# Second routing, experts and output of a two-layer transformer block merged into one stage, with attention outputs kept on the chip

### What is the reference?

```python
x = x + xattn0(layernorm(x), ctx)               # 16 heads of 16
x = x + moe0(layernorm(x))                      # 64 experts, top 4
x = x + xattn1(layernorm(x), ctx)               # 16 heads of 64; its last step is o @ w_o (1024 -> 256)
x = x + ffn1(layernorm(x))

def ffn1(x):
    r = x.reshape(2048, 256)
    a = layer_norm(r, attn_nw, attn_nb)
    g = softmax(a @ wg); e = argmax(g)          # 8 experts, top 1, capacity 256: later tokens are dropped
    moe = g[e] * (gelu(a @ inter_w[e] + inter_b[e]) @ output_w[e] + output_b[e])   # 256 -> 1024 -> 256
    mlp = gelu(a @ res_inter_w + res_inter_b) @ res_output_w + res_output_b        # 256 -> 1024 -> 256
    c = softmax(a @ res_coef)                   # two columns
    return mlp * c[:, :1] + moe * c[:, 1:] + r
```

### What was edited?

Attention outputs stay in SBUF in four buffers `o1`, one a batch, and the dense MLP's weights are loaded during the attention. Routing and experts become one block, `tail_stage`. TensorE's order of the batches changes: three products first, then the parts of the batches interleaved. The expert's weights go into the `o1` buffers as these come free, four experts deep. The residual-plus-MLP rows, with two more columns (the gate's weight and the token's number), are scattered to the experts' slots in DRAM (`xb1`), and are also stored straight to the output. Each expert loads its rows of `xb1`; VectorE adds bias, weight and base, and GpSimd scatters the final rows to the output by token number. `y1`, the gathers, `base` and the last sum over all tokens are gone. `xb1` is filled ahead with a number out of bounds, so that empty slots are not written. The residual of batches 0 and 3 stays in SBUF.

```diff
-        blank = st.sb("blank", [P, 1024])
-        blanks = [d["xe0_blocks"][i] for i in range(E0 * CAP0 // 512)] + [d["xe1_blocks"][i] for i in range(E1 * CAP1 // 512)]
+        blank, skipped = st.sb("blank", [P, 4 * D]), st.sb("skipped", [P, 4 * XW])
+        blanks = ([(d["xe0_blocks"][i], blank) for i in range(E0 * CAP0 // 512)] +
+                  [(d["xe1_blocks"][i], blank) for i in range(E1 * CAP1 // 512)] +
+                  [(d["xb1_blocks"][i], skipped) for i in range(E1 * CAP1 // 512)])
...
-                sp.wait_ge(s["added"], 1)
-                sp.dma_start(d["x2"][0].rearrange("(t p) f -> p t f", p=P), x4[:, :, :]).then_inc(s["x_saved"], 16)
-                sp.wait_ge(s["x_saved"], 16)
...
-        o_n = [st.sb(f"o_n{i}", [P, S]) for i in range(4)]
-        rows = st.sb("rows", [P, R, D])
+        o1, rows = c["o1"], c["o1"][B - 1].rearrange("p k (a f) -> p (k a) f", f=D)
...
+                sp.dma_start(c["w1"][:, :, :], io["L1_ffn_res_inter_w"].rearrange("(k p) f -> p k f", p=P)).then_inc(s["next_in"], 16)
+                sp.dma_start(c["w2"][:, :, :], io["L1_ffn_res_output_w"].rearrange("(k p) f -> p k f", p=P)).then_inc(s["next_in"], 16)
...
-                        if pair >= 4:
-                            act.wait_ge(s_saved[pair % 4], 16 * (pair // 4))
-                        nc.scalar.copy(o_n[pair % 4][:, :], ps_o[:, :]).then_inc(s["o_copied"], 1)
+                        b, p = divmod(pair, 2 * QUADS)
+                        if b == B - 1 and p == 0:
+                            act.wait_ge(s["added"], B - 1)
+                        nc.scalar.copy(o1[b][:, p, :], ps_o[:, :]).then_inc(s["o_copied"], 1)
...
+        x2 = [c["x2_first"], st.sb("x21", [P, NT, D]), st.sb("x22", [P, NT, D]), c["mask"][:, :, 0:D]]
+        xn, xT = c["mask"][:, :, D:2 * D], c["xT"][0]
+        x3 = c["xT"][1].rearrange("p k (h f) -> p (k h) f", f=D)
+        a = [st.sb(f"a{i}", [P, NT, D]) for i in range(B)]
+        base = [st.sb(f"base{i}", [P, NT, XW]) for i in range(B)]
+        mlp, hT = st.sb("mlp", [P, NT, D]), st.sb("hT", [P, KI, S])
...
+        e_w1 = [c["o1"][i][:, 0:4, :].rearrange("p (k a) s -> p k (a s)", k=KD) for i in range(DEPTH)]
+        e_w2 = [c["o1"][i][:, 4:8, :].rearrange("p k (a f) -> p (k a) f", f=D) for i in range(DEPTH)]
...
+                for e in range(DEPTH):
+                    sp.wait_ge(s["product"], 2 * e + 2)
+                    load_w(e)
+                for b in range(B - 1):
+                    save_base(b)
+                sp.wait_ge(s["rows_out"], 16 * NT * B)
+                load_rows(0)
+                load_rows(1)
+                save_base(B - 1)
+                sp.wait_ge(s["bases_out"], 16 * NT * B)
+                load_bases(0)
+                load_bases(1)
+                for e in range(E1):
+                    if e + 2 < E1:
+                        sp.wait_ge(s["turned1"], e + 1)
+                        load_rows(e + 2)
+                    if e + DEPTH < E1:
+                        sp.wait_ge(s["y"], HALVES * (e + 1))
+                        load_w(e + DEPTH)
+                    if e + 2 < E1:
+                        sp.wait_ge(s["y_out"], HALVES * (e + 1))
+                        load_bases(e + 2)
+                sp.wait_ge(s["base_saved"], 16 * B)
...
+                for b in range(B):
+                    nc.gpsimd.iota(base[b][:, :, D + 1], pattern=[[P, NT]], base=b * S, channel_multiplier=1,
+                                   allow_small_or_imprecise_dtypes=True).then_inc(s["tokens"], 1)
+                pool.wait_ge(s["tokens"], B)
                 for b in range(B):
                     pool.wait_ge(s["placed"], b + 1)
+                    nc.gpsimd.tensor_tensor(r.slot_skip[:, :], r.slot[:, :], r.skip[:, :], ALU.add).then_inc(s["slots_free"], 1)
+                    pool.wait_ge(s["slots_free"], b + 1)
+                    nc.gpsimd.tensor_copy(slot_write[:, b, :], r.slot_skip[:, :]).then_inc(s["slots_made"], 1)
+                    pool.wait_ge(s["slots_made"], b + 1)
+                    for t in range(NT):
+                        nc.gpsimd.indirect_dma_start(out=d["xe1"], out_offset=bass.IndirectOffsetOnAxis(ap=slot_write[:, b, t:t + 1], axis=0),
+                                                     in_=a[b][:, t, :], in_offset=None, bounds_check=E1 * CAP1 - 1,
+                                                     oob_is_err=False).then_inc(s["rows_out"], 16)
+                    pool.wait_ge(s["m_out"], 2 * b + 2)
+                    for t in range(NT):
+                        nc.gpsimd.indirect_dma_start(out=d["xb1"], out_offset=bass.IndirectOffsetOnAxis(ap=slot_write[:, b, t:t + 1], axis=0),
+                                                     in_=base[b][:, t, :], in_offset=None, bounds_check=E1 * CAP1 - 1,
+                                                     oob_is_err=False).then_inc(s["bases_out"], 16)
+                pool.wait_ge(s["base_saved"], 16 * B)
+                for e in range(E1):
+                    for h in range(HALVES):
+                        i = HALVES * e + h
+                        pool.wait_ge(s["y_out"], i + 1)
+                        nc.gpsimd.indirect_dma_start(out=out_rows, out_offset=bass.IndirectOffsetOnAxis(ap=token[e % 2][:, h:h + 1], axis=0),
+                                                     in_=final[i % 4][:, :], in_offset=None, bounds_check=N - 1,
+                                                     oob_is_err=False).then_inc(s_final[i % 4], 16)
+                for i in range(4):
+                    pool.wait_ge(s_final[i], 16 * (E1 * HALVES // 4))
...
+                product(0, ps_y)
+                product(1, ps_h)
+                pe.wait_ge(s["summed"], 1)
+                product(2, ps_y)
+                turn(0)
+                score(0)
+                mlp_first(0)
+                pe.wait_ge(s["summed"], 3)
+                product(3, ps_y)
+                count(0)
+                for b in range(1, B):
+                    turn(b)
+                    score(b)
+                    mlp_second(b - 1)
+                    count(b)
+                    mlp_first(b)
+                mlp_second(B - 1)
...
+                expert_turn(0)
+                expert_first(0)
+                expert_turn(1)
+                for e in range(E1):
+                    if e + 1 < E1:
+                        expert_first(e + 1)
+                    expert_second(e)
+                    if e + 2 < E1:
+                        expert_turn(e + 2)
...
+                def norms_first(b):
+
+                    banks = ps_h if b == 1 else ps_y
+                    if b in (1, 2):
+                        dve.wait_ge(s_x[b - 1], 16)
                     for half in range(2):
                         dve.wait_ge(s["product"], 2 * b + half + 1)
+                        last = nc.vector.tensor_tensor(x3[:, 2 * half:2 * half + 2, :], x2[b][:, 2 * half:2 * half + 2, :],
+                                                       banks[half][:, :].rearrange("p (t f) -> p t f", t=2), ALU.add)
                     last.then_inc(s["summed"], 1)
                     nc.vector.drain()
                     layer_norm(nc, x3, *nb, xn, 1e-5)
                     nc.vector.drain()
+                    nc.vector.tensor_tensor(base[b][:, :, 0:D], x3[:, :, :], xn[:, :, :], ALU.add)
+
+                def norms_second(b):
+                    layer_norm(nc, xn, *nb, a[b], 1e-12)
...
+                for b in (0, 1):
+                    norms_first(b)
+                    norms_second(b)
+                pick(0)
+                norms_first(2)
+                norms_second(2)
+                place(0)
+                pick(1)
+                norms_first(3)
+                place(1)
+                mlp_out(0)
+                norms_second(3)
+                for b in (2, 3):
+                    pick(b)
+                    place(b)
+                    mlp_out(b - 1)
+                mlp_out(B - 1)
+
+                def expert_xT(e):
+                    dve.wait_ge(s["turned1"], e + 1)
+                    if e >= 2:
+                        dve.wait_ge(s["h1"], (e - 1) * (KI // 2))
+                    nc.vector.tensor_copy(xT1[e % 2], ps_x[e % 2][:, :].rearrange("p (k s) -> p k s", k=KD)).then_inc(s["xT1_out"], 1)
+
+                def expert_out(e):
+                    dve.wait_ge(s_bases[e % 2], 16 * (e // 2 + 1))
+                    if e >= 2:
+                        for h in range(HALVES):
+                            dve.wait_ge(s_final[(HALVES * (e - 2) + h) % 4], 16 * (e // 2))
+                    nc.vector.tensor_copy(token[e % 2][:, :], bases[e % 2][:, :, D + 1])
+                    for h in range(HALVES):
+                        i = HALVES * e + h
+                        dve.wait_ge(s["y"], i + 1)
+                        nc.vector.tensor_tensor(biased[h][:, :], ps_y[h][:, 0:D], e_b2[:, e, :], ALU.add)
+                        nc.vector.drain()
```

(127 more changed lines are left out.)

282 lines of the change are left out of this document (69 added, 213 removed).

### What does the profiler show before the change?

The page is one execution under the profiler, slowest core; times in us unless marked ns, Lnnn a source line. Parts: engine busy times, 40 slices in busy tenths (PEclk is TensorE's granted clock), DMA queues, the critical chain, the costliest instruction groups (busy, mean ns, idle before and its releaser), DMA issues. The chain is left out here.

```text
span 1624.6 us, 23331 instructions
## 1 busy us (share of the span) xinstructions
PE 1409.9 (87%) x7248; PEld 926.2 (57%) x7248; DVE 794.7 (49%) x2234; ACT 656.7 (40%) x1444; POOL 534.0 (33%) x712
## 2 busy tenths in 40 slices
PE   6679999989758999996999999999967889867991
PEld 4356667666536777763444444444436557546881
DVE  6767777756612333304676776766523542610001
ACT  2446666633312222223566666666620221311220
POOL 1077887704560000032666475444410110110003
PEclk9989999999878999997999999999988998988996
DMA  6785654133547889965223132211142220025553
GB/s 206 231 225 157 183 185 154 46 111 140 181 173 246 279 282 283 285 201 203 72 87 108 56 124 73 74 56 62 46 140 71 78 80 21 21 30 202 194 175 117
DMA packets 194631, 229.84 MB, mean 141 GB/s; under 512 B 29854, under 2 KB 160625, under 8 KB 194528
## 3 DMA queue, kind: packets, MB, share of 16 engines
q1 hardware_dynamic: 158048, 172.94, 33.9%
q10 hardware_dynamic: 28800, 35.66, 6.1%
q0 software_dynamic: 7680, 19.95, 3.9%
HBM read 137.17 MB, written 92.36 MB: 141 GB/s over the span
## 5 line engine op out<-in xcount | busy, mean ns | idle before, releaser
L1188 POOL TENSOR_SCALAR a_prob<-a_prob,a_recip 128x512 f32<-128x512 f32 x256 | 174.2, 692 | 209.1 <-DVE a_recip L1312 208.5
L1356 ACT ACTIVATE a_prob<-a_ps_s,a_nmax 128x512 f32<-128x512 f32 x256 | 174.1, 686 | 88.4 <-DVE a_nmax L1307 82.9
L1307 DVE TENSOR_REDUCE a_nmax<-a_ps_s 128x1 f32<-128x512 f32 x256 | 163.7, 681 | 58.7 <-PE a_ps_s L1225 58.6
L410 POOL TENSOR_SCALAR a_low<-a_low,a_nmax 128x512 f32<-128x512 f32 x256 | 173.2, 693 | 56.9 <-DVE a_nmax L467 56.9
L490 ACT ACTIVATE a_pT<-a_ps_t 128x512 f32<-128x512 f32 x256 | 150.0, 600 | 100.4 <-PE a_ps_t L430 90.7
L1234 PEld LDWEIGHTS a_ps_t<-c_ident,a_prob 128*128 128x128 f32 x1024 | 110.4, 141 | 104.4 <-issue 62.4
L430 PE MATMUL a_ps_t<-c_ident,a_low 128*128 128x128 f32 x1024 | 154.5, 273 | 1.6 <-POOL a_low L410 1.6
L1234 PE MATMUL a_ps_t<-c_ident,a_prob 128*128 128x128 f32 x1024 | 141.3, 281 | 5.2 <-POOL a_prob L1188 4.7
L430 PEld LDWEIGHTS a_ps_t<-c_ident,a_low 128*128 128x128 f32 x1024 | 128.5, 142 | 25.4 <-POOL a_low L410 4.0
L977 DVE COPY e_xT<-e_ps_x 128x512 f32<-128x512 f32 x64 | 44.2, 691 | 181.3 <-PE e_ps_x L893 181.3
L904 PE MATMUL e_ps_h<-e_xT,e_w 128*128 128x256 f32 x512 | 129.1, 396 | 2.9 <-issue 1.7
(11 more groups left out here) (209 smaller groups left out, 2221.4 us busy)
## 6 DMA issues: line engine op xcount, KB each, us to landing
scratch_xe<-a_blank SPq DMA_DIRECT2D x36, 512.0 KB, 4.5
e_rows<-scratch_xe SPq DMA_DIRECT2D x72, 256.0 KB, 4.0
scratch_y<-e_y ACTq DMA_DIRECT2D x72, 256.0 KB, 3.9
e_w<-in_L_ffn_w SPq DMA_DIRECT2D x64, 256.0 KB, 2.8
e_w<-in_L_ffn_w SPq DMA_DIRECT2D x64, 128.0 KB, 3.2
a_kT<-scratch_kT SPq DMA_DIRECT2D x16, 512.0 KB, 4.1
a_v<-scratch_v SPq DMA_DIRECT2D x16, 512.0 KB, 5.0
scratch_o<-a_o_n SPq DMA_DIRECT2D x32, 256.0 KB, 2.1
```

Of the source, the lines that this page charges most:

```text
L410: nc.gpsimd.tensor_scalar(low[u % LOW][:, :], low[u % LOW][:, :], -1.0, nmax[:, u:u + 1], ALU.mult, ALU.add).then_inc(s["shifted"], 1)
L1188: nc.gpsimd.tensor_scalar(prob[w % PROBS][:, h, :], prob[w % PROBS][:, h, :], recip[:, 2 * w + h:2 * w + h + 1], 1.0, ALU.mult, ALU.mult). ...
L1307: nc.vector.tensor_reduce(nmax[:, 2 * u + h:2 * u + h + 1], ps_s[u % 2][h][:, :], AX, ALU.max, negate=True).then_inc(s["maxed"], 1)
L1356: nc.scalar.activation(prob[u % PROBS][:, h, :], ps_s[u % 2][h][:, :], ACT.Exp, bias=nmax[:, 2 * u + h:2 * u + h + 1], accum_out=total[:, ...
```

### How fast was the old version?

| | |
|---|---|
| time, median | 1623.29 us |
| the profiled execution's own time, and its span | 1626.3 us, 1624.6 us |
| PE, DVE, ACT, POOL busy share | 87%, 49%, 40%, 33% |
| granted TensorE clock, mean | 0.941 |
| routing stage, TensorE: product (x256), MLP first half (x128), second half (x256), logits | 65.0, 63.8, 56.1, 10.3 us |
| granted clock in 1200 to 1240, 1280 to 1320, 1520 to 1560 us | 0.72, 0.91, 1.00 |

### What did the forecast say?

TensorE was taken to bound the kernel after the attention, except at four waiting places. Terms 11 + 24 + 19 - 2 + 25 = 77 us less gave 1546 us; with some 4 us for the clock, 1550 us, range 1536 to 1568.

### What happened to the run time?

New time over old: 0.9481, so faster.

The kernel takes 1540.56 us, the median of 4 runs (1540.29 to 1543.22), beside 1623.27 us for the kernel before: a ratio of 0.9481, with a 95% interval of 0.9461 to 0.9501. That is 82.7 us less, 9.4 us under the forecast of 1550 us and inside its range of 1536 to 1568 us. In a later comparison on another chip the unchanged kernel took 1541.92 us, a ratio of 0.9478 (0.9459 to 0.9497).

What follows compares the result with a forecast made beforehand.

Steps and rivals of the forecast that it cites:

- the clock's term: In the denser routing, a granted clock below full may give back some 4 us of the gain.
- Start: From the attention's last copy to the first product: with outputs kept on the chip, about 11 us go.
- Routing: From the first product to the last MLP matmul: about 236 us before, estimated at 212 us, so 24 us less.
- one new wait: In routing, batch 0's first MLP half waits for exponentials behind VectorE's norms of batch 1: about 12 us of idle TensorE.
- Handover: Between routing and experts: the 20.8 us wait for the expert rows shrinks to about 3 us, 19 us less.
- Experts: Experts' stretch: activations' wait hidden, but VectorE's late copy leaves about 2 us in six of eight; 1 to 3 us more.
- The route to "slower": Experts: base-row loads, two scatters and VectorE's waits pace each at 25 us, not 15; 1626 us; chance of slower 0.02.
- End: After the last output copy: 31.6 us of store, gathers and sum become about 6 us, 25 us less.

### Why was the prediction right, and where it was off?

The forecast was 1550 us, from five stretches of TensorE's time behind the second attention. The time is 1540.56 us, within the range, and the four stretches from which it expected a gain are where the time fell. Two steps of the routing were off, its sum and the sign of the clock's term, and smaller terms of the experts and of the end were mis-sized.

**The main cause.** TensorE bounds this part of the kernel and does the same matmuls in both; what went is the time in which it stood still at four places, and 10 us that its matmuls in the routing took longer at a lower clock. Of 83.1 us of span, the routing gave 32.4, the end 23.0, the handover to the experts 20.9 and the start 11.8, while the experts took 3.5 and the attention 1.4 more. With the old experts' stage and its gathers put back, and the new routing kept, the kernel took 1582.38 us on a chip on which the kernel before takes 1629.32 us: 39 us more than with the whole change, by the two ratios. A handover of 22.2 us and an end of 32.1 us returned, and the routing stayed at 202.2 us. So the merged experts' stage is worth the handover and the end, and the routing's gain does not depend on it.

**Start: right.** 11 us were forecast and 11.8 us measured, from 12.1 to 0.3 us. With the attention output stored and reloaded again, in the new order, the first product waited 11.46 us and ran 2.4 us longer, the routing from that product on took 204.1 us, and the kernel 9 us more.

**Routing: the right direction, too small.** 24 us were forecast, 32.4 measured (235.2 to 202.7 us). The forecast's own parts were 171 us for the twelve blocks (four products, eight MLP halves), 19 us for the small matmuls and 12 us for one new wait, which make 202, and it then wrote 212; the 10 us between had no row and did not come. That the parts meet the measured 202.7 us is partly luck, as their errors cancel. The blocks took 178.4 us (56.0 for the products, 61.5 and 60.9 for the MLP's halves) at clocks in part lower than the experts', and the small matmuls about 11, for a busy time of 189.7 us; the idle time is 12.8 us, but the one new wait is only 6.2 of it. That wait is real and has the cause given: ScalarE cannot take batch 0's first MLP half before its exponentials, and these wait for VectorE at the norms of batch 1. It ends in these rows of the kernel after:

```profile
1254.61 0.18 DVE L1697 TENSOR_REDUCE tl_nmax<-tl_ps_l 128x4 f32<-128x32 f32 x1
...
1257.00 1.28 ACT L1656 ACT_TABLE_LOAD   x1
1258.29 1.27 ACT L1656 ACTIVATE tl_hT<-tl_ps_h,late_b 128x512 f32<-128x512 f32 x2
1259.03 3.78 PE L1561 MATMUL tl_ps_h<-c_maskb,late_w 128*128 128x512 f32 x4 [6.17 <-ACT tl_hT L1656]
```

TensorE stood still from 1252.9 us. VectorE began the choice of batch 0 at 1254.6, ScalarE had done its eight exponentials by 1257.0, and a load of its function table took 1.28 us more. In three runs with other edits, where the eight matmuls ahead of the wait took 3.7 us in place of 5.4, the wait is 7.9 us. The rest of the 12.8 us of idle time is mostly four waits of 1.2 us for copies of the transposed rows. With the choice moved ahead of a norm, the wait was gone and the kernel took 1532.55 us beside 1541.92.

**The clock: wrong sign.** The forecast gave back 4 us for a granted clock below full in the denser routing. The clock rose, from 0.90 to 0.95 over the stretch, and the same 792 instructions took 189.7 us in place of 199.8. The forecast had priced the blocks at the experts' clock (0.99) and named no gain of clock over the kernel before; it was 10 us. With the old order of the batches and everything else new, the clock was 0.90 again and the matmuls took 199.5 us, with 20.7 us of idle time in place of 12.8; the kernel took 16 us more. So with the reloads taken away first, they are worth about 15 us of the routing's gain and the order 17.5. The other way round it is not so: in the new order, with a buffer for each batch, the output reloaded from DRAM made the routing only 1.4 us longer, beside its wait at the start. The Trainium skill, in "TensorE: Matmul & The Clock Gate", section "HAM oscillation — how this bites in real kernels", describes a kernel whose matmuls restart at the lower clock after each wait for a DMA, so that each wait costs more than its own length; this case agrees, with 16.46 us for the product that followed an idle stretch of 11.46 us, and 14.05 us behind one of 0.93 us.

**Handover: right.** 19 us were forecast, 20.9 measured (23.3 to 2.4 us). Before, the routing's last store, a new block, 16 small loads of biases, which took the issuing engine 9.5 us, and the first load of rows stood in a line; after, weights, biases and rows were there before TensorE needed them, and what is left is a wait of 1.95 us for VectorE, which copies the first expert's turned rows behind the last MLP output.

**Experts: right, one term a little short.** The forecast was 1 to 3 us more, the measured stretch 3.5 us more (122.3 to 125.7). The activations' wait between the halves of an expert went (5.1 us over the stretch), and a new wait came ahead of the first half of seven experts: 0.8 us for one and 1.3 us for six, 8.6 us in all, which makes the 3.5 us. The forecast put it down to VectorE, which writes an output before it copies the turned rows, and at 2 us. That is the smaller part, about 0.5 us of each 1.3, as the 0.8 us stand where no output is ahead; the larger part is that TensorE transposes the rows directly ahead of the matmuls that use them. With the transposes, their copies and the loads of the rows placed earlier, the stretch was 116.6 us and an expert 14.25 us, in place of 15.78 after and 15.07 before. That settles that the order of the work on TensorE and VectorE, not the two scatters and the base rows, is what made it longer. The route to "slower" that the forecast named, experts paced at 25 us by those transfers, did not come: no TensorE wait for the rows or the bases shows in the kernel after.

**End: right, 2 us too much.** 25 us were forecast, 23.0 measured (31.7 to 8.7 us). Before, the store of the last result (2.09 us) came first, then 16 gathers from 1596.6 to 1617.0 us on GpSimd, the last one's landing, the sum and a store. After, all but the last scatter are issued while TensorE works, and the last output, one scatter (issued at 1534.6 us, landed 2.4 us later) and the end of the program stay. The forecast had about 6 us for them; 4.2 us pass from the last matmul to the landing, and then 4.5 us to the span's end in which no engine and no DMA shows work, and for which it had no term. The Trainium skill, in "DMA: Bandwidth & Descriptors", section "Anatomy of one DMA — SWDGE (gpsimd) path", gives each such transfer a fixed cost of about 2.0 us beside the time for its bytes; the 2.4 us for 128 rows of 1 KB agree with that.

### What carries over to other kernels?

Cut the span where the bounding engine hands over from stage to stage, and price each cut from the trace: such gaps add up, and they can be removed one by one. When the bounding engine is TensorE, count the matmuls beside a removed wait too: here a wait of 6.2 us came with 3.1 us of slower matmuls and one of 11.5 us with 2.4 us, while the idle time inside the routing fell by 15 us without the reloads and the matmuls ran no faster in all (199.8 and 199.5 us), as the products gained 8.9 us and the matmuls at the start of each batch lost about as much. Before an output is kept on the chip to save its reloads, see whether a buffer for each would hide them: here, in the new order, they then cost 1.4 us inside the routing beside 10.5 us at its start. When stages are merged, look at both orders: the bounding engine should have other work between making something and using it, and on the helper engine a copy that is needed next should stand ahead of an output that nobody waits for.

### What did the runs show that was not expected?

The granted clock went down in stretches in which TensorE hardly stood still. In the kernel after, the second MLP half of batch 1 took 16.97 us (14.06 for batch 0), behind transposes and 10-column matmuls with waits of at most 1.2 us:

```profile
1323.60:1330.00 6.40, 6.40 (x17) 5.18 (x18) 2.06 (x20) 2.08 (x16) 0.00 (x0) 0.54 0.03 10
1330.00:1340.40 10.40, 10.40 (x49) 9.05 (x49) 0.00 (x0) 0.00 (x0) 0.00 (x0) 1.00 0.01 2
```

The clock is near the lower of its two levels in the first window (0.54; 1.2 of 2.4 GHz is 0.50) and full in the second. What in the batch's start sets it off was not tried. With this order of the batches, second halves of batches 0 to 2 come directly behind transposes and 10-column matmuls, and over the six profiles of it 16 of these 18 took 15.5 to 17.0 us (14.06 for batch 0 in two), while batch 3's, directly behind its first half, took 14.08 in all six.

Eight exponentials with their row sums, each of 0.27 us and 0.2 us by their own rows on ScalarE, were done in 2.1 us (1254.9 to 1257.0), little over half of the 3.8 us that these durations sum to.
